# Splitting a message into bf16 parts before or after it is spread by low one-hots

## The edit

The silu is now taken twice, into f32 and into bf16, the latter being the first part. GpSimd makes the other two bf16 parts with a subtraction, a copy and a subtraction on the narrow message (16 values an edge). ScalarE stretches the 8-wide low one-hot to 128 bf16 columns. VectorE spreads each part with a product of bf16 operands, three for each half, and does so one half later in its order. TensorE reads three separate bf16 buffers and waits for the spread instead of the tail. The buffers in `edge_keys` are laid out anew.

```diff
@@ -242,9 +242,12 @@
         away = node_space[:, :, :].rearrange("p w e -> p (w e)")[:, 0:SUB_MAX * BLK8 // 2].bitcast(BF16)
         hot_wz = [node_space[:, :, :].rearrange("p w e -> p (w e)")[:, 1400 + s * 448:1400 + (s + 1) * 448].bitcast(BF16)
                   for s in range(2)]
-        spread = [edge_keys[:, s * 2240:s * 2240 + SUB_MAX * P] for s in range(2)]
-        rest = [edge_keys[:, s * 2240 + 896:s * 2240 + 896 + SUB_MAX * P] for s in range(2)]
-        tail = [edge_keys[:, s * 2240 + 1792:s * 2240 + 1792 + SUB_MAX * P // 2].bitcast(BF16) for s in range(2)]
+        spread = [[edge_keys[:, s * 2240 + i * 448:s * 2240 + i * 448 + SUB_MAX * P // 2].bitcast(BF16) for i in range(3)]
+                  for s in range(2)]
+        hot_low = [edge_keys[:, s * 2240 + 1344:s * 2240 + 1344 + SUB_MAX * P // 2].bitcast(BF16) for s in range(2)]
+        part_l3 = [[edge_keys[:, s * 2240 + 1792 + i * 56:s * 2240 + 1848 + i * 56].bitcast(BF16) for i in range(3)]
+                   for s in range(2)]
+        left_l3 = [edge_keys[:, s * 2240 + 1960:s * 2240 + 2072] for s in range(2)]
         assert 2 * 2240 <= 6 * T
         ends = 0
         finals = []
@@ -370,8 +373,10 @@
         s_silu = sem("message_silu_ready")
         s_hot8 = sem("src_low_one_hot_ready")
         s_spread = sem("spread_message_ready")
-        s_rest = sem("spread_rest_ready")
-        s_tail = sem("spread_tail_ready")
+        s_rest = sem("message_rest_ready")
+        s_mid = sem("message_mid_ready")
+        s_hotlow = sem("src_low_one_hot_stretched")
+        s_tail = sem("message_low_ready")
         s_away = sem("src_block_distance_ready")
         s_hoteven = sem("src_block_one_hot_even_ready")
         s_hotodd = sem("src_block_one_hot_odd_ready")
@@ -645,15 +650,15 @@
             pool.wait_ge(s_table, 2)
 
             def split(q, h):
-                n = SUB[h][1] - SUB[h][0]
-                pool.wait_ge(s_spread, q + 1)
-                if not isinstance(q, int) or q >= 2:
-                    pool.wait_ge(s_used3, q - 1)
-                nc.gpsimd.tensor_tensor(rest[h][:, 0:n * P], spread[h][:, 0:n * P], upper(spread[h])[:, 0:n * P],
-                                        ALU.subtract).then_inc(s_rest, 1)
+                n = (SUB[h][1] - SUB[h][0]) * D
+                pool.wait_ge(s_silu, 2 * q + 2)
+                nc.gpsimd.tensor_tensor(left_l3[h][:, 0:n], msg_l3[h][:, 0:n], part_l3[h][0][:, 0:n], ALU.subtract
+                                        ).then_inc(s_rest, 1)
                 pool.wait_ge(s_rest, q + 1)
-                nc.gpsimd.tensor_tensor(tail[h][:, 0:n * P], rest[h][:, 0:n * P], upper(rest[h])[:, 0:n * P],
-                                        ALU.subtract).then_inc(s_tail, 1)
+                nc.gpsimd.tensor_copy(part_l3[h][1][:, 0:n], left_l3[h][:, 0:n]).then_inc(s_mid, 1)
+                pool.wait_ge(s_mid, q + 1)
+                nc.gpsimd.tensor_tensor(part_l3[h][2][:, 0:n], left_l3[h][:, 0:n], part_l3[h][1][:, 0:n], ALU.subtract
+                                        ).then_inc(s_tail, 1)
 
             for g in range(NG):
                 split(2 * g, 0)
@@ -738,8 +743,15 @@
                 act.wait_ge(s_pre, q + 1)
                 if not isinstance(q, int) or q >= 2:
                     act.wait_ge(s_spread, q - 1)
-                nc.scalar.activation(msg_l3[h][:, 0:n], msg_pre[h][:, 0:n], ACT.Silu,
-                                     scale=float((D * A8) ** -0.5)).then_inc(s_silu, 1)
+                for to in (msg_l3[h], part_l3[h][0]):
+                    nc.scalar.activation(to[:, 0:n], msg_pre[h][:, 0:n], ACT.Silu,
+                                         scale=float((D * A8) ** -0.5)).then_inc(s_silu, 1)
+
+            def stretch(q, h):
+                n = SUB[h][1] - SUB[h][0]
+                act.wait_ge(s_hot8, q + 1)
+                nc.scalar.copy(hot_low[h][:, 0:n * P].rearrange("p (c d) -> p c d", d=D),
+                               hot8[h][:, 0:n * LO8][:, :, None].to_broadcast([P, n * LO8, D])).then_inc(s_hotlow, 1)
 
             def distance(g):
                 if not_first(g):
@@ -759,9 +771,11 @@
 
             def last_layer(g, s, i):
                 silu(2 * g, 0)
+                stretch(2 * g, 0)
                 if has_next(g):
                     distance(g + 1)
                 silu(2 * g + 1, 1)
+                stretch(2 * g + 1, 1)
                 if has_next(g):
                     one_hot(g + 1, 1 - s)
             pairs(act, last_layer, tail=2)
@@ -1412,16 +1426,18 @@
 
                 def spread_out(q, h):
                     n = SUB[h][1] - SUB[h][0]
-                    dve.wait_ge(s_hot8, q + 1)
-                    dve.wait_ge(s_silu, q + 1)
+                    dve.wait_ge(s_hotlow, q + 1)
+                    dve.wait_ge(s_tail, q + 1)
                     if not isinstance(q, int) or q >= 2:
                         dve.wait_ge(s_used3, q - 1)
-                    V.tensor_tensor(spread[h][:, 0:n * P].rearrange("p (k l d) -> p k l d", l=LO8, d=D),
-                                    hot8[h][:, 0:n * LO8].rearrange("p (k l) -> p k l", l=LO8)[:, :, :, None
-                                                                                               ].to_broadcast([P, n, LO8, D]),
-                                    msg_l3[h][:, 0:n * D].rearrange("p (k d) -> p k d", d=D)[:, :, None, :
-                                                                                             ].to_broadcast([P, n, LO8, D]),
-                                    ALU.mult).then_inc(s_spread, 1)
+                    by = "p (k l d) -> p k l d"
+                    for i in range(3):
+                        last = V.tensor_tensor(spread[h][i][:, 0:n * P].rearrange(by, l=LO8, d=D),
+                                               hot_low[h][:, 0:n * P].rearrange(by, l=LO8, d=D),
+                                               part_l3[h][i][:, 0:n * D].rearrange("p (k d) -> p k d", d=D)[:, :, None, :
+                                                                                            ].to_broadcast([P, n, LO8, D]),
+                                               ALU.mult)
+                    last.then_inc(s_spread, 1)
 
                 def dst_hots(g, s, i):
 
@@ -1442,7 +1458,7 @@
                                     attr8_sb[:, tiles, :][:, :, None, :].to_broadcast([P, n, D, A8]), ALU.mult
                                     ).then_inc(s_prod, 1)
                     if not isinstance(q, int) or q >= 2:
-                        dve.wait_ge(s_spread, q - 1)
+                        dve.wait_ge(s_hotlow, q - 1)
                     V.tensor_tensor(hot8[h][:, 0:n * LO8].rearrange("p (k l) -> p k l", l=LO8),
                                     count[:, None, 0:LO8].to_broadcast([P, n, LO8]),
                                     src_lane[:, tiles][:, :, None].to_broadcast([P, n, LO8]), ALU.is_equal).then_inc(s_hot8, 1)
@@ -1458,13 +1474,15 @@
                             last = V.tensor_scalar(hot_odd[s][:, k * BLK8:(k + 1) * BLK8], count_c[:, :],
                                                    src_blk8[:, bass.ds(g * G + k0 + k, 1)], None, ALU.is_equal)
                         last.then_inc(s_hotodd, 1)
-                    spread_out(q, h)
+                    if not isinstance(q, int) or q >= 1:
+                        spread_out(q - 1, 1 - h)
 
                 def last_layer(g, s, i):
                     half(2 * g, g, 0, s, i)
                     half(2 * g + 1, g, 1, s, i)
                 dst_hots(0, 0, 0)
                 pairs(dve, last_layer, tail=2)
+                spread_out(NHALF - 1, 1)
                 dve.wait_ge(s_summed3, 1)
 
                 lin = float(D ** -0.5)
@@ -1807,10 +1825,10 @@
                 def add_by_src(q, h, s, i):
                     k0, k1 = SUB[h]
                     pe.wait_ge(s_hoteven if h == 0 else s_hotodd, i + 1)
-                    pe.wait_ge(s_tail, q + 1)
+                    pe.wait_ge(s_spread, q + 1)
                     hot = hot_odd[s] if h else hot_even[s]
                     for k in range(k1 - k0):
-                        for part_of in (upper(spread[h]), upper(rest[h]), tail[h]):
+                        for part_of in spread[h]:
                             last = add(acc_src, part_of[:, k * P:(k + 1) * P], hot[:, k * BLK8:(k + 1) * BLK8])
                     last.then_inc(s_used3, 1)
```

## What the kernel has to compute

```python
x_j = node_features[col]                       # col = dst
m = jnp.einsum('ei,ej,ijh->eh', x_j, edge_attr_e3nn, W_msg_tp) * norm_msg_tp
m = jax.nn.silu(m)
m = m @ W_msg_lin * norm_lin
agg = jax.ops.segment_sum(m, row, num_segments=n_nodes)   # row = src
```

## Baseline

| | us |
|---|---|
| median of 3 runs | 3387.46 (3387.39 to 3390.04) |
| the profiled execution's own time | 3388.82 |
| its span in the profile | 3385.8 |
| VectorE busy, whole span | 1982.1 (59%) |
| TensorE busy, whole span | 2313.2 (68%) |
| GpSimd busy, whole span | 1940.9 (57%) |
| ScalarE busy, whole span | 1684.3 (50%) |

### One profiled run, no edit

One profiled execution on the slowest core, in us unless ns is written; L12 is line 12 of the kernel. 1 busy time (PEld: TensorE's weight loads), 2 busy tenths in 40 slices (PEclk: granted clock), 3 DMA queues, 4 the chain that ended last, 5 costly groups with the idle time before them and its releaser, 6 DMA issues.

```text
span 3385.8 us, 63336 instructions
## 1 busy us (share of the span) xinstructions
PE 2313.2 (68%) x19614; PEld 1910.6 (56%) x19615; DVE 1982.1 (59%) x4189; ACT 1684.3 (50%) x3594; POOL 1940.9 (57%) x1896
## 2 busy tenths in 40 slices
PE   1659999987999999764333333333334588888885
PEld 1549999966888888632333333333333455555552
DVE  7766666646777777454222222222222599999995
ACT  0017777732555555134544555544553366666661
POOL 0017777735666666102777777777775166666661
PEclk9979999988999999888555555555555599999998
DMA  3013222212222111067000000000000122222220
GB/s 130 0 24 82 42 36 36 36 34 49 47 47 44 33 33 31 8 278 319 7 7 7 7 7 7 7 7 7 7 7 5 62 82 81 90 81 81 85 81 3
DMA packets 118391, 172.26 MB, mean 51 GB/s; under 512 B 47572, under 2 KB 95372, under 8 KB 114616
## 3 DMA queue, kind: packets, MB, share of 16 engines
q1 hardware_dynamic: 66744, 154.68, 14.2%
q0 software_dynamic: 51584, 16.86, 5.6%
HBM read 122.16 MB, written 49.26 MB: 51 GB/s over the span
## 4 chain that ended last, share of the span: by engine, by line
POOL 27%; PE 24%; DVE 19%; issue 15%; DMA 11%; ACT 2%; DVEq 2%; POOLq 0%; SPq 0%; ACTq 0%
POOL rows L619 27%; PE acc L1549 12%; PE acc L1526 7%; DMA rows<-t_table,gather_row 4%; DVE rows L1450 4%; DVE edge_keys L1419 4%; DMA rows<-x_table,gather_row 3%; DVE big L1440 3%; DMA t_table<-big 2%; DVE big L1458 2%; ACT msg L741 1%; PE acc L1704 1%; PE acc L1728 1%; PE acc L1767 1%; PE acc L1839 1%
## 5 line engine op out<-in xcount | busy, mean ns | idle before, releaser
L1526 PE MATMUL acc<-select,hot_lane 128*128 128x32 f32 (+2 forms) x4836 | 736.5, 319 | 683.0 <-DVE select L1082 683.0
L1526 PEld LDWEIGHTS acc<-select,hot_lane 128*128 128x128 f32 x4836 | 721.0, 239 | 703.3 <-issue 701.7
L619 POOL DMA_INDIRECT rows<-t_table,gather_row x806 | 769.1, 954 | 264.5 <-issue 229.2
L681 ACT ACTIVATE node_work<-count,edge_keys 128x128 bf16<-128x128 f32 x2418 | 725.5, 386 | 35.6 <-PE acc L1526 15.8
L1549 PE MATMUL acc<-big 128*128 128x144 bf16 (+1 forms) x7254 | 700.5, 260 | 37.4 <-DVE big L950 37.4
L1549 PEld LDWEIGHTS acc<-big 128*128 128x128 bf16 x7254 | 597.9, 102 | 121.1 <-DVE big L950 38.6
L619 POOL DMA_INDIRECT rows<-h_table,src_node x434 | 410.3, 946 | 248.2 <-issue 115.2
L619 POOL DMA_INDIRECT rows<-x_table,gather_row x372 | 360.7, 970 | 306.4 <-DMA x_table<-xc 193.3
L687 ACT ACTIVATE hot_lane<-node_work 128x1664 f32<-128x1664 bf16 x186 | 295.9, 1591 | 424.2 <-PE acc L1526 422.0
L1526 PE MATMUL acc<-big,edge_keys 128*128 128x400 bf16 x2418 | 431.5, 334 | 72.4 <-POOL edge_keys L655 72.4
L928 DVE TENSOR_TENSOR sq_e<-rows 128x208 f32<-128x208 f32 x62 | 23.9, 386 | 620.9 <-DMA rows<-t_table,gather_row 620.9
(11 more groups left out here) (315 smaller groups left out, 2872.2 us busy)
## 6 DMA issues: line engine op xcount, KB each, us to landing
t_table<-big SPq DMA_DIRECT2D x25, 1840.0 KB, 6.5
hot_lane<-near_rows SPq DMA_DIRECT2D x62, 416.0 KB, 4.2
hot_lane<-window_rows SPq DMA_DIRECT2D x62, 416.0 KB, 3.7
big<-lane_rows SPq DMA_DIRECT2D x62, 224.0 KB
rows<-t_table,gather_row POOLq DMA_INDIRECT x806, 2.4
big<-lane_rows SPq DMA_DIRECT2D x62, 192.0 KB, 3.3
rows<-h_table,src_node POOLq DMA_INDIRECT x434
big<-in_attr SPq DMA_DIRECT2D x1, 6448.0 KB, 19.3
```

The source lines that it names most:

```text
L619: nc.gpsimd.indirect_dma_start(out=rows[:, s, k, 0:dim], out_offset=None, in_=table, in_offset=bass.IndirectOffsetOnAxis(ap=row[:, t:t + 1 ...
L681: last = nc.scalar.activation(lane_far[:, k * P:(k + 1) * P], count[:, 0:P], ACT.Abs, scale=-1.0, bias=dst_key[:, bass.ds(g * G + k, 1)])
L1526: return M.matmul(to, lanes, mv, start=False, stop=False, skip_group_check=True)
```

## A guess before measuring

VectorE's order was taken to bound the 62 groups: 10.21 - 2.2 - 1.95 + 2.9 gives 9.0 us, ScalarE and TensorE 9.1 us, with handovers 9.6 us. Saving 62 x 0.6, 37 us, gives 3350 us, range 3305 to 3400.

## On the chip

The edit hardly moved the run time (+0.21%).

The changed kernel takes 3396.13 us (3393.72 to 3400.53) beside 3389.19 us (3387.39 to 3393.65) for the kernel before in the same comparison: a ratio of 1.0021, 95% interval 1.0011 to 1.0030. It is about 7 us slower, inside the predicted range but on the other side of the forecast. The profiled span is 3396.5 us.

The account below looks back on a forecast made before the run.

Parts of the forecast that it names:

- the last of the sum: Per group of the last sweep: from three engines near 9.1 us to 9.6 us a group, handovers included.
- Three engines near 9.1 us: Per group after the change: VectorE 9.0 us, ScalarE 9.1 us, TensorE 9.1 us, handing work over in every half.
- the 9.6 us of the forecast: Time forecast for one group of 13 edge tiles in the last sweep, down from 10.21 us.
- VectorE as the bound before: Last sweep, kernel before: VectorE, busy 100% of a group's 10.21 us, bounds the sweep of 62 groups by its order.
- The blocking by GpSimd: In VectorE's one-hots: an estimated 2.2 us per group of busy time is waiting for GpSimd, which the change removes.
- The bf16 products: Six added VectorE products per group, at twice the f32 rate: 2.9 us, bringing VectorE to 9.0 us.
- the way to a slower kernel that was named: Broadcast operand keeps six products at f32 rate: 5.9 us, VectorE 12.0 us a group, 3498 us; slower overall 0.19.
- ScalarE and TensorE: Per group: ScalarE grows from 6.7 to 9.1 us by two silu and two stretches; TensorE needs 9.1 us.

## Review

### Why the forecast of a faster kernel was wrong

**The main cause.** The change cut VectorE's work, but it made TensorE's adds of a half wait for products that stand at the end of VectorE's next half, and so closed a loop over two engines. The loop runs through the adds of a group's first half (the even one, 7 tiles) and the gather of a second half (the odd one, 6 tiles) on TensorE, 4.89 us with the handover, then VectorE's whole odd half and the products at its end, 5.47 us, then the adds again. Their sum, 10.36 us, is the time of a group; it was 10.21 us when VectorE, its waiting for GpSimd included, set it. The proof is that the same work with the three products put ahead of the one-hots took 9.48 us a group and 3335.73 us against 3384.62 us for the kernel before, ratio 0.9856. Undoing the delay, so that VectorE spreads a half at that half's own end, is no way out: it took 3435.79 us, since VectorE then waits for the narrow parts.

**The step that failed** is the last of the sum: "Three engines near 9.1 us hand work to each other in every half, so I take 9.6 us". It gave 0.5 us for all handovers, as though the engines ran beside each other once each had enough work. They don't along the loop: there TensorE's 4.89 us and VectorE's 5.47 us are added, not compared. The half by which the change delays the products, which closes the loop, has no term in the sum. The trace of the kernel before had the pieces, among them the 21 adds:

```profile
3005.02 3.71 PE L1526 MATMUL acc<-big,edge_keys 128*128 128x400 bf16 x21 [0.59 <-POOL edge_keys L655]
```

What was missed is to follow which operation of one group would release the next group's.

With the products ahead of the one-hots the group's 9.48 us come near the 9.6 us of the forecast, but that is luck: VectorE's own work was put 0.5 us too low, and the 0.5 us for handovers did not arise there, where VectorE is busy 100 of 100 us.

**VectorE as the bound before: read from the trace, and nothing speaks against it.** It was busy 100 of 100 us; no run cut its work in the kernel before. After the change it is busy 93, and it no longer sets the time by its volume. Leaving out most of its destination one-hots, 0.37 us a group off the loop, left the time unchanged (ratio to the kernel before 1.0018, the change 1.0021), because its wait for TensorE grew from 0.67 to 1.11 us. Leaving out two of its six block one-hots, in the loop, took 3340.85 us, 51 us less than the changed kernel's 3391.7 us in the same comparison (an estimate, by its ratio).

**The blocking by GpSimd: right in kind, near in size.** Part of VectorE's busy time before was put down to waiting for GpSimd, 2.2 us a group. Beside the one-hot of 48 elements (1.03 us) and the block one-hots (2.19 us) the kernel before showed these:

```profile
3007.95 0.69 DVE L1446 TENSOR_TENSOR hot_small<-count,src_lane 128x56 f32<-128x56 f32 x1
...
3009.57 1.00 DVE L1429 TENSOR_SCALAR select<-hot_lane,part 128x1664 bf16<-128x1664 bf16 x1
```

The two small one-hots fell from 1.03 and 0.69 to 0.20 us each, the block one-hots from 2.19 to 1.68, the destination one-hots from 1.00 to 0.64, together 2.2 us. The Trainium skill, "SBUF — State Buffer", section "SBUF: two separate sides", says that VectorE with two SBUF inputs or in a two-port mode and GpSimd take their shared port pair as an exclusive lock, and the one that comes second waits for the other's whole instruction. The trace agrees: the small one-hot, which reads two SBUF operands, ended at 3003.18 us, GpSimd's subtraction at 3003.12. One reading was off: the 0.21 us for a free block one-hot shared the time behind GpSimd's end among six, though the first had begun before it. With two left out the four took 1.01 us, 0.25 us each.

**The bf16 products: right in rate, too cheap in sum.** In the run with the delay undone GpSimd is idle beside the products: there three products of 768 elements took 1.49 us and three of 896 took 1.69. The difference, 0.20 us, is 0.5 ns an element, where the f32 spread took 0.94 and 1.08 us, 1.1 ns an element. That is twice the rate, so the way to a slower kernel that was named, products at the f32 rate, did not come about. The Trainium skill, "VectorE: DVE Perf Modes", section "Mode 2×_1P — pack two bf16 into one 32-bit read", gives two results a cycle for such operands. The trace agrees with the factor. But the six took 1.85 + 1.76, 3.6 us in the changed kernel, not 2.9. Undisturbed they take 1.69 + 1.49, 3.2 us: halving the f32 time had halved the part that does not grow with the elements too, which is 0.3 us. The other 0.4 us are GpSimd's short operations, which still hold VectorE up. VectorE's own work came to 93% of 10.36, 9.7 us, instead of 9.0. This alone would have left a gain, since it is below 10.21.

**ScalarE and TensorE: near enough.** ScalarE was put at 9.1 us and is busy 8.4 (81% of 10.36). TensorE was put at 9.1 and is busy 8.9. Neither binds: with the products ahead of the one-hots both rise, to 90 and 94 of 100 us.

### What to carry to other kernels

Before moving an operation one step later in an engine's order to hide a wait, follow what it releases: if that comes back to the same engine within the next turn, the period is at least the sum of the pieces along the way (here 4.89 + 5.47 us), even when every engine's share is smaller. Within a turn, put first what another engine is waiting for and last what is needed a turn later; here the order alone, three products ahead of six one-hots, was worth 56 us. And when every engine's share falls a little below full while the time doesn't fall, look for a closed chain, and cut work on and off it to prove it: here 0.45 us a group off the loop gave nothing and 0.83 us on it gave 51 us.

### What the runs showed of the hardware

The blocking goes both ways. With two block one-hots left out, GpSimd's subtraction on 96 elements, which took 0.36 us with the delay undone, is shown for 2.12 us, from 3007.04 to 3009.16. VectorE's block one-hots and bf16 products run without a gap until 3008.94, and the three products take the 1.69 us that they took with GpSimd idle. GpSimd's timeline of that run:

```profile
3007.04 2.12 POOL L655 TENSOR_TENSOR edge_keys<-msg,edge_keys 128x96 f32<-128x96 f32 x1 [2.98 <-ACT edge_keys L747]
3009.23 0.26 POOL L658 CAST edge_keys<-edge_keys 128x96 bf16<-128x96 f32 x1
```

A narrow operation on GpSimd is far from free: a subtraction of 112 elements took 0.40 us with VectorE idle and 0.6 us in the changed kernel. In the kernel before one of 896 elements took 1.68 us, so an eighth of the elements cost a quarter to a third of the time.
